# Four graph layers on eight cores: bias rows added by VectorE, gamma and beta of the layer norm folded into the next layer's weights, and a new opening

## The diff under test

The rows of bias, gamma and beta are no longer loaded broadcast to all partitions (two transfers, 128 and 512 KB); they come as one row and are spread by three one-row matmuls (`sr0` to `sr2`), which ScalarE copies out. VectorE moves the projections of layers 0, 2 and 3 out of PSUM and adds the bias row on the way (`p0c`, `v2c`, `p3c`); ScalarE's copies and GpSimd's three adds per pair are gone. The layer norm gives only the normalised value: gamma is multiplied into the weights of layer 2 by GpSimd, and beta times those weights (`bt2`) into its biases. The residual of layer 2 still needs gamma and beta: GpSimd makes it (`x2r`) in two passes. Identity, columns and scalars come as one transfer from ScalarE's queue, with the first turned x; the orders of all engines, the PSUM banks and the order of loads are new. The step `warm` (eight 128x128 matmuls on ones) stands in TensorE's order between `xt1:6` and `kb3:3`.

```diff
-ROW_PARTS = ((FC_B0, GAMMA), (GAMMA, len(ROWS)))
+ROW_PARTS = ((FC_B0, BETA), (BETA, B_FC3), (B_FC3, len(ROWS)))
 SPREAD = ("L0_gnn_q_w", "L0_gnn_k_w", "L3_gnn_w_q", "L3_gnn_w_k")
-COLUMNS = ("L2_gnn_b_q", "L2_gnn_b_k", "L1_gnn_bq", "L1_gnn_bk", "L0_gnn_fc_b", "L3_gnn_b_fc", *SPREAD)
-BQ2, BK2, BQ1, BK1, B0_COL, B3_COL, Q_W0, K_W0, W_Q3, W_K3 = range(len(COLUMNS))
+COLUMNS = ("L2_gnn_b_q", "L2_gnn_b_k", "L1_gnn_bq", "L1_gnn_bk", "L0_gnn_fc_b", "L3_gnn_b_fc",
+           "L1_gnn_beta", "L1_gnn_gamma", *SPREAD)
+BQ2, BK2, BQ1, BK1, B0_COL, B3_COL, BETA_COL, GAMMA_COL, Q_W0, K_W0, W_Q3, W_K3 = range(len(COLUMNS))
 SCALARS = ("L0_gnn_q_b", "L0_gnn_k_b", "L3_gnn_b_q", "L3_gnn_b_k", "L2_gnn_b_g")
 Q_B0, _, B_Q3, _, B_G2 = range(len(SCALARS))
 DIRECT = 2
+WARM = 8
+BETA_ROW = 16
...
-sp0:0 cst:0 p0:0 kb0:0 p0:1 pt0:0 kb0:1 cst1:0 pv0:0 comb:0 pt0:1 xt1:0 p0:2 tt1:0 xc1:0 s1:0 pv0:1 sp3:0 pt1:0
...
+cst:0 sp0:0 sr0:0 sr1:0 p0:0 sr2:0 kb0:0 p0:1 cst1:0 kb0:1 pt0:0 comb:0 pv0:0 p0:2 xt1:0 bt2:0 kb0:2 pt0:1 tt1:0
+pv0:1 xc1:0 s1:0 xt1:1 pt0:2 sp3:0 pt1:0 tt1:1 pv1:0 xc1:1 s1:1 p0:3 pv0:2 xt2:0 pt1:1 p0:4 xt1:2 pv1:1 kb0:3 kt2:0
...
+pv1:4 xt3:3 pv0:6 pv3:2 s1:5 p3:3 xt1:6 warm:0 kb3:3 tt1:6 pt1:5 xt2:4 xc1:6 pv1:5 v2:4 pt3:3 s1:6 kt2:4 pt0:7 qt2:4
...
-            load_xt(0)
-            sp.dma_start(columns[:], ins["columns"]).then_inc(s["columns_loaded"], 16)
-            sp.dma_start(ident[:], ins["ident"]).then_inc(s["ident_loaded"], 16)
             load_adj(0)
             load_xt(1)
             load_x(0)
-            load_rows(0)
...
+            def warm_up(pair):
+
+                pe.wait_ge(s["ones_done"], 1)
+                for _ in range(WARM):
+                    last = pe.matmul(bank_of("warm", pair)[:, 0:P], ones[:], ones[:], start=True, stop=True)
+                last.then_inc(drained["warm"], 1)
+
+            def spread_added_rows(part):
+                def emit(pair):
+                    pe.wait_ge(s["spread_loaded"], 16)
+                    pe.wait_ge(s["ones_done"], 1)
+                    take_bank(pe, f"sr{part}", pair)
+                    first, end = ((len(SPREAD) + i) * D for i in ROW_PARTS[part])
+                    pe.matmul(bank_of(f"sr{part}", pair)[:, 0:end - first], ones[0:1, :], spread[:, first:end],
+                              start=True, stop=True).then_inc(made[f"sr{part}"], 1)
+                return emit
...
+            def beta_products2(pair):
+
+                pe.wait_ge(s["table_loaded"], 16)
+                take_bank(pe, "bt2", pair)
+                bank = bank_of("bt2", pair)
+                for i, name in enumerate(("2q", "2k")):
+                    pe.wait_ge(s[f"weight{name}_loaded"], 16)
+                    for m in range(C):
+                        for c in range(C):
+                            first = (i * C + m) * 2
+                            pe.matmul(bank[:, first:first + 2], wide[name][:, c, m * P:(m + 1) * P],
+                                      column[:, c, BETA_COL:BETA_COL + 2], start=(c == 0), stop=(c == C - 1))
+                pe.wait_ge(s["weight2v_loaded"], 16)
+                for c in range(C):
+                    last = pe.matmul(bank[:, BETA_ROW:BETA_ROW + DX], column[:, c, BETA_COL:BETA_COL + 1].broadcast_to([P, P]),
+                                     wide["2v"][:, c, :], start=(c == 0), stop=(c == C - 1))
+                last.then_inc(made["bt2"], 1)
...
-            def copy_projection(name, dst, buffer, columns_read, last_read):
-                def emit(pair):
-
-                    ready(act, columns_read, pair)
-                    read_out(act, last_read, pair, buffer)
-                    act.activation(at(dst, pair), banks_of(name, pair)[:, :, 0:D], ACT.Copy).then_inc(drained[name], 1)
-                return emit
+            def copy_context1(pair):
...
+            act.dma_start(flat4(at(xt0, 0)), ins["x_turned"][0]).then_inc(xt_loaded[0], 16)
+            act.dma_start(table[:], ins["table"]).then_inc(s["table_loaded"], 16)
...
-                dve.memset(gate_const2[:, :, 1], 0.0)
-                dve.tensor_copy(gate_const2[:, :, 0], scalars[:, B_G2:B_G2 + 1].broadcast_to([P, G]))
-                dve.tensor_scalar(q_bias2[:], column[:, :, BQ2], HD ** -0.5, None, ALU.mult).then_inc(s["gate2_done"], 1)
+                dve.wait_ge(s["table_loaded"], 16)
+                ready(dve, made["bt2"], pair)
+                dve.wait_ge(drained["sr1"], 1)
+                bank = bank_of("bt2", pair)
+                products = bank[:, 0:4 * C].rearrange("p (i m o) -> p i m o", i=2, m=C)
+                dve.tensor_tensor(q_bias2[:], products[:, 0, :, 0], column[:, :, BQ2], ALU.add)
+                dve.tensor_tensor(k_bias2[:], products[:, 1, :, 0], column[:, :, BK2], ALU.add)
+                dve.tensor_copy(gate_const2[:, :, 1], bank[:, BETA_ROW + D + 1:BETA_ROW + DX].broadcast_to([P, G]))
+                dve.tensor_tensor(gate_const2[:, :, 0], bank[:, BETA_ROW + D:BETA_ROW + D + 1].broadcast_to([P, G]),
+                                  scalars[:, B_G2:B_G2 + 1].broadcast_to([P, G]), ALU.add)
+                dve.tensor_tensor(value_row2[:], bank[:, BETA_ROW:BETA_ROW + D], row(BV2), ALU.add).then_inc(drained["bt2"], 1)
+                dve.wait_ge(drained["bt2"], 1)
+                dve.tensor_scalar(q_bias2[:], q_bias2[:], HD ** -0.5, None, ALU.mult).then_inc(s["gate2_done"], 1)
...
+            def biased_projection(name, dst, buffer, added, row_done, columns_read, last_read):
+                def emit(pair):
+
+                    if pair == 0:
+                        dve.wait_ge(row_done, 1)
+                    ready(dve, columns_read, pair)
+                    ready(dve, made[name], pair)
+                    read_out(dve, last_read, pair, buffer)
+                    dve.tensor_tensor(at(dst, pair), banks_of(name, pair)[:, :, 0:D],
+                                      added.rearrange("p (o d) -> p o d", o=1).broadcast_to([P, G, D]), ALU.add)\
+                       .then_inc(drained[name], 1)
...
-            def scaled_deviation1(pair):
-
-                if pair == 0:
-                    dve.wait_ge(s["rows1_loaded"], 16)
+            def layer_norm1(pair):
                 ready(dve, s["mean1"], pair)
-                read_out(dve, s["x2_ready"], pair, "gam1")
+                ready(dve, s["rstd1"], pair)
+                read_out(dve, made["xt2"], pair, "x2")
+                read_out(dve, s["x2_kept"], pair, "x2")
                 for g in range(G):
-                    last = dve.scalar_tensor_tensor(out=at(gam1, pair)[:, g, :], in0=at(sum1, pair)[:, g, :],
-                                                    scalar=at(mean1, pair)[:, g, 0:1], in1=row(GAMMA),
-                                                    op0=ALU.subtract, op1=ALU.mult)
-                last.then_inc(s["gamma1"], 1)
-
-            def layer_norm1(pair):
-                ready(dve, s["rstd1"], pair)
-                ready(dve, s["gamma1"], pair)
-                read_out(dve, made["xt2"], pair, "x2")
-                read_out(dve, s["xb2"], pair, "x2")
-                for g in range(G):
-                    last = dve.scalar_tensor_tensor(out=at(x2, pair)[:, g, :], in0=at(gam1, pair)[:, g, :],
-                                                    scalar=at(rstd1, pair)[:, g:g + 1],
-                                                    in1=row(BETA), op0=ALU.mult, op1=ALU.add)
+                    last = dve.tensor_scalar(at(x2, pair)[:, g, :], at(sum1, pair)[:, g, :], at(mean1, pair)[:, g, 0:1],
+                                             at(rstd1, pair)[:, g:g + 1], ALU.subtract, ALU.mult)
                 last.then_inc(s["x2_ready"], 1)
...
-            def scale_queries2(pair):
-
-                pool.wait_ge(s["weight2q_loaded"], 16)
-                pool.tensor_scalar(wide["2q"][:, :, 0:D], wide["2q"][:, :, 0:D], HD ** -0.5, 0.0, ALU.mult, ALU.add)\
-                    .then_inc(s["scaled2q"], 1)
+            def scale_weight2(name, width, factor):
+                def emit(pair):
+
+                    ready(pool, made["bt2"], pair)
+                    for c in range(C):
+                        last = pool.tensor_scalar(wide[name][:, c, 0:width], wide[name][:, c, 0:width],
+                                                  column[:, c, GAMMA_COL:GAMMA_COL + 1], factor, ALU.mult, ALU.mult)
+                    last.then_inc(s[f"scaled{name}"], 1)
+                return emit
...
-            def input_plus_bias0(pair):
-                moved(pool, x_loaded, pair)
-                if pair == 0:
-                    pool.wait_ge(s["rows0_loaded"], 16)
-                read_out(pool, drained["pv0"], pair, "xb0")
-                pool.tensor_tensor(at(xb[0], pair), at(x0, pair), both(FC_B0), ALU.add).then_inc(s["xb0"], 1)
-
-            def input_plus_bias2(pair):
+            def both(index):
+
+                return rows[:, index:index + 1, :].broadcast_to([P, G, D])
+
+            def residual_input2(pair):
```

(114 more changed lines are left out.)

148 lines of the change are left out of this document (77 added, 71 removed), and 68 rows, old and new, of tables (BANKS, PRODUCTS, RINGS).

## The program it belongs to

```python
# layer 0 and layer 3 (same form, own weights)
proj = feats @ W + b
q, k = proj @ w_q + b_q, proj @ w_k + b_k
atten = softmax(leaky(q + k.T + (1 - adj) * -1e9))
out = atten @ proj + feats
# layer 1
attn = where(adj == 0, 0, softmax(where(adj == 0, -1e18, (x@Wq+bq) @ (x@Wk+bk).T / 16)))
z = x + (attn @ x) @ Wc
out = (z - mean(z)) * rsqrt(var(z) + 1e-5) * gamma + beta
# layer 2, 8 heads of 32
Q, K, V = x @ W_q + b_q, x @ W_k + b_k, x @ W_v + b_v
scores = Q @ K.T / sqrt(32) + a[:, None] + c[None, :] + b_g + log(adj + 1e-9)   # a = x @ w_g[:256], c = x @ w_g[256:]
out = softmax(scores) @ V + x
```

## The kernel as it stood

| what | before |
|---|---|
| time, median of 3 runs (lowest to highest) | 216.89 us (216.48 to 219.2) |
| the profiled execution: time, span of its slowest core | 216.86 us, 215.0 us |
| TensorE busy | 193.0 us (90%) |
| VectorE busy | 152.6 us (71%) |
| ScalarE busy | 157.2 us (73%) |
| GpSimd busy | 74.7 us (35%) |
| waits of TensorE from 28 to 160 us | 132 us less 125.95 us busy |
| mean granted TensorE clock, cores 0 to 3, 4 to 7 | 0.984, 0.988 |

### Profiler output for the unedited kernel

How to read it: one execution, slowest core, us unless ns; L and a number is a source line. 1 busy time by engine, 2 the same in 40 slices (tenths; PEclk the granted TensorE clock), 3 DMA queues, 4 the chain that set the end, 5 groups by cost and what they waited for, 6 DMA issues and landing times. The chain is left out here.

```text
span 215.0 us, 5646 instructions; the slowest of 8 cores (211.9 to 215.0 us)
## 1 busy us (share of the span) xinstructions
PE 193.0 (90%) x1744; PEld 171.2 (80%) x1744; DVE 152.6 (71%) x621; ACT 157.2 (73%) x550; POOL 74.7 (35%) x74
## 2 busy tenths in 40 slices
PE   2999998979989999899999999998999879797863
PEld 0788895969879899599987989997999768685741
DVE  0324539976898786989749996998579975665661
ACT  2015448647789999987899975777869999999360
POOL 0004557896625043205418510855113200220031
PEclk9999699999999999999999999999999999999995
DMA  3798800511060000052000301000010000010012
GB/s 112 183 243 273 165 19 2 124 52 49 3 122 2 3 2 5 2 108 66 2 3 2 101 0 43 11 3 0 0 52 2 5 0 3 2 49 4 0 49 98
DMA packets 10462, 10.52 MB, mean 49 GB/s; under 512 B 833, under 2 KB 9281, under 8 KB 10434
## 3 DMA queue, kind: packets, MB, share of 16 engines
q1 hardware_dynamic: 10434, 10.18, 18.4%
HBM read 8.08 MB, written 2.10 MB: 47 GB/s over the span
## 5 line engine op out<-in xcount | busy, mean ns | idle before, releaser
L737 ACT ACTIVATE te_sb<-te_sb,nmax 128x128 f32<-128x128 f32 x128 | 49.7, 396 | 1.9 <-DVE nmax L1025 1.9
L1025 DVE CUSTOM_DVE_ANT_0 te_sb<-ps,pair_bias_sb 128x128 f32<-128x128 f32 x128 | 28.7, 285 | 4.3 <-PE ps L555 4.0
L737 ACT ACTIVATION_READ_ACCUMULATOR te_sb<-te_sb,nmax 128x1 f32 x128 | 24.9, 195 | 0.0
L684 ACT ACTIVATE e_sb<-leaky_sb,nmax 128x128 f32<-128x128 f32 x48 | 18.9, 400 | 6.9 <-DVE nmax L914 4.6
L675 ACT ACTIVATE fp_sb<-ps 128x512 f32<-128x512 f32 x16 | 9.5, 591 | 17.0 <-DVE qk_sb L869 17.0
L859 DVE TENSOR_TENSOR xlo<-ps,xhi 128x512 fp32r<-128x512 f32 x24 | 16.4, 685 | 7.2 <-ACT xhi L667 7.2
L531 PE MATMUL ps<-fp_sb,pt_sb 128*128 128x256 f32 x64 | 18.7, 418 | 1.4 <-ACT pt_sb L694 0.9
L1157 POOL TENSOR_TENSOR xb_sb<-x,rows 128x512 f32<-128x512 f32 x8 | 10.4, 1304 | 26.8 <-DVE y L957 20.5
L566 PE MATMUL ps<-ident,te_sb 128*128 128x128 f32 x128 | 18.1, 275 | 1.4 <-ACT ptm_sb L717 0.9
L717 ACT ACTIVATE ptm_sb<-ps 128x512 f32<-128x512 f32 x32 | 17.9, 597 | 1.0 <-PE ps L566 0.7
L1152 POOL TENSOR_TENSOR x2b<-x,rows 128x512 f32<-128x512 f32 x8 | 10.4, 1303 | 21.4 <-DVE x L1065 19.7
(11 more groups left out here) (131 smaller groups left out, 574.5 us busy)
## 6 DMA issues: line engine op xcount, KB each, us to landing
xt<-in_x_turned SPq DMA_DIRECT2D x8, 256.0 KB, 4.8
x<-in_x SPq DMA_DIRECT2D x8, 256.0 KB, 5.4
out<-y SPq DMA_DIRECT2D x8, 256.0 KB, 2.5
adj<-in_adj SPq DMA_DIRECT2D x8, 128.0 KB, 3.6
rows<-in_rows SPq DMA_DIRECT2D x1, 512.0 KB, 10.1
w_2v<-in_W_v_and_gate SPq DMA_DIRECT2D x1, 258.0 KB, 9.6
w<-in_fc_w_t SPq DMA_DIRECT2D x1, 256.0 KB, 3.4
te_sb<-in_Wq_t SPq DMA_DIRECT2D x1, 256.0 KB, 7.5
```

What stands on the lines that cost most here:

```text
L684: last = act.activation(at(e[n], pair)[:, g, :], at(lk[n], pair)[:, g, :], ACT.Exp, bias=at(nmax[n], pair)[:, g:g + 1], accum_out=at(rsum[ ...
L737: last = act.activation(at(te2, pair)[:, j, c, g, :], at(te2, pair)[:, j, c, g, :], ACT.Exp, scale=-1.0, bias=at(nmax2, pair)[:, j, c, g:g ...
L1025: last = dve.tensor_tensor_reduce(at(te2, pair)[:, j, c, g, :], bank_of(f"sc{j}", pair)[:, (c * G + g) * P:(c * G + g + 1) * P], at(pair_b ...
```

## A guess before measuring

TensorE was taken to bound the kernel until 160 us, with ScalarE leading from 180 to 200 us. Additions of 8.8 us and savings of 8.5 us nearly cancel: 217 us, range 211 to 221.5 us.

## Measured

The kernel now needs 4.7% more time.

| what | before | after |
|---|---|---|
| median of the runs (lowest to highest) | 217.94 us (216.48 to 219.2) | 227.67 us (227.37 to 228.85) |
| ratio to before, with its 95% interval | | 1.0471 (1.0397 to 1.0545) |
| profiled execution: time, span of its slowest core | 216.86 us, 215.0 us | 227.37 us, 225.6 us |
| spans of the eight cores | 211.9 to 215.0 us | 217.7 to 225.6 us |

What follows compares the result with a forecast made beforehand.

Steps and rivals of the forecast that it cites:

- no clear change: Whole kernel: time stays within 2% of before, chance 0.59, against 0.24 for faster and 0.17 for slower.
- 5.5 us more for the opening: TensorE's opening: spreads at 4 us and products with beta at 3 us, less the 1.5 us wait for the columns.
- 5.2 us less for all behind it: After the opening: eight warm matmuls add 1.8 us; layer norm saves 1.5 us, ScalarE's copies 2.5 us, freer middle 3 us.
- The 1.5 us wait for the columns: TensorE's opening: the change takes this wait away, saving 1.5 us.
- The spreads, 4 us: TensorE's opening: three new spreads of 1280 columns, 5.2 us at the opening's pace, counted as 4 us added.
- Products with beta, 3 us: TensorE's opening: 16 small records and two calls over 258 columns add 3 us.
- The eight warm matmuls, 1.8 us: TensorE far behind the opening, nothing waiting for them: 0.22 us each, 1.8 us added.
- put on TensorE before 160 us moves the end: TensorE hardly stops from 4.1 to 160 us, so anything added in its opening or order until then moves the end.
- The savings behind the opening, 7 us: Behind the opening: layer norm 1.5 us, ScalarE's copies near the end about 2.5 us, freer queues and middle 3 us.
- ScalarE's copies and freer middle: Five ScalarE copies gone near the end, about 2.5 us; freer DMA queues and ScalarE in the middle, 3 us.
- the layer norm: On the chain: two passes of gamma and beta go, the second alone 1.51 us, one shorter pass remains; saves 1.5 us.
- The way to a faster kernel: Opening: spreads fall into time before the first x and weights land and cost nothing; then about 211 us.

## Afterwards

### Why the prediction was wrong

The forecast was no clear change, 217 us in a range of 211 to 221.5 us. Measured were 227.67 us against 217.94 us. The main cause of the 10 us is TensorE's opening, the time up to the first product with the combined weights of layer 1, which got 11.8 us longer on the slowest cores. Three one-row matmuls for the bias rows stand in it, one more block of small products (beta times the weights), and a first product that waits for a later transfer; and all of it runs at half rate for longer. The spreads are the largest part: with the rows loaded as before and all else of the change kept the kernel took 221.38 us, so 6.3 us go with the spreads and ScalarE's copies of them. The same three matmuls put alone into the kernel before made it 223.77 us in place of 218.34 us.

For the slowest cores of the two profiled executions the account is this. The opening ended at 28.0 us before and at 39.8 us after, 11.8 us later. TensorE's first matmul came at 4.1 and 6.8 us: 2.7 us. Its time at half rate was 17.5 and 26.9 us, of which half is lost: 4.7 us. The remaining 4.4 us are more work: at full rate the two large spreads took 1.88 us, the small one 0.69 us and the products with beta 2.66 us. (That is 5.2 us, so the account is good to about 1 us.) From the end of the opening on it took 187.0 us before and 185.8 us after. Of these parts the spreads were tested; the later first matmul and the products with beta are read from the timeline alone. With the spreads taken out they are what is left: by the medians of the eight cores the opening was then still 4.8 us longer than before (31.1 and 26.3 us), 2.3 us of it the later first matmul (5.9 and 3.6 us), and the time behind it 1.8 us shorter (184.6 and 186.4 us).

Sorted by place, the prediction had 5.5 us more for the opening and 5.2 us less for all behind it. Measured were 11.8 us more and 1.2 us less. So two steps failed: the price of the opening, by 6.3 us, in its term for the wait and in its term for the spreads, and the savings behind it, by 4.0 us. The wait first. In the kernel before, the spread for the logits ran from 4.11 us on for 2.07 us, and this was TensorE's next step, without a wait of its own; the 1.5 us stood on the weight load (PEld) that goes with it:

```profile
6.11 2.72 PE L397 MATMUL ps<-columns 128*128 128x2 f32 x12
```

Point by point:

- **The 1.5 us wait for the columns, booked as a saving: off by 4.2 us, the largest single term of the opening.** Two things were wrong. The wait was that of the weight load and not of the matmuls, as the line above shows, so there was nothing to save. And the change brought a loss: identity, columns and scalars now come as one table from ScalarE's queue behind 256 KB of x, and the order puts the products that need it first; the table was issued at 1.20 us, landed at 6.78 us, and TensorE's first matmul moved from 4.1 to 6.8 us. The Trainium skill, "DMA: Bandwidth & Descriptors", section "Issuing engines are not separate DMA queues", says that transfers begun by different engines run on the same 16 DMA engines and interleave. By that rule a second queue doesn't bring the table sooner, and the trace agrees: the table (78.5 KB) took 5.5 us from issue to landing where the columns (12.5 KB) had taken 3.9 us, and the DMA engines were 74% busy from 4 to 6 us and 96% from 6 to 8 us. How much of it is the table's size and how much the x ahead of it is not shown.
- **The spreads, 4 us, with the rate of the opening taken as given: off by 1.4 to 2.3 us.** The term measured 6.3 us when taken out and 5.4 us when put in alone. The prediction saw that the opening ran at half the later pace but asked only what the spreads cost themselves. On the slowest core they took 4.8 us (3.61 and 1.22 us); what they do to the moment at which the rate doubles has to be added. That moment came at 12 to 18 us before, and after the change at 17 to 19 us on four cores and at 32 to 34 us on the other four, whose opening ended at 38.1 to 39.8 us and not at 32.5 to 34.5 us. The time is that of the slowest core, so one late core is enough. How much of the 5.4 and 6.3 us is this delay is not shown exactly: 0.6 to 1.5 us lie beyond the 4.8 us, less than the intervals of the two ratios.
- **Products with beta, 3 us.** Close: from 36.80 to 39.46 us, 2.66 us at full rate.
- **The eight warm matmuls, 1.8 us.** Wrong: they fill a wait. With them moved to the front the same place of TensorE's order took 2.34 us in place of 2.36 us. So not all that is put on TensorE before 160 us moves the end.
- **The savings behind the opening, 7 us** (5.5 us for ScalarE's copies and freer middle, 1.5 us for the layer norm). The mechanisms are there, but the sum is too large. ScalarE fell from 157.2 to 146.6 us of work, and one pass of 0.41 us for each graph replaced two of 0.48 us; the 1.51 us on which the layer norm was priced was one long instruction of 16. TensorE's idle time behind the opening fell from 17.6 to 13.8 us on the slowest cores, 3.8 us, the measure of what it could gain. Its busy time grew there by 2.6 us, and the stretch got only 1.2 us shorter. Cores whose clock stayed up until close to the end needed 183.7 us against 185.9 to 186.4 us on such cores before: 2.2 to 2.7 us, the most that I can credit to folding gamma and beta and to moving the adds. The others fell for 3.4 us at a time from 198 to 204 us on, where TensorE has waits, and most of them needed about 2 us more.
- **The way to a faster kernel, that the spreads fall into time in which x and weights had not landed.** It didn't happen: with the spreads taken out the first projection started at 10.6 us and not at 14.7 us, so the data were there.

The idle time behind the opening comes from the stretches of the slowest core. Before, TensorE was busy for 125.96, 34.29 and 9.20 us of the 187.0 us. After:

```profile
39.80:160.00 120.20, 117.68 (x1111) 108.39 (x1110) 97.60 (x391) 88.68 (x313) 46.80 (x48) 1.00 0.10 31
160.00:200.00 40.00, 38.20 (x445) 34.96 (x444) 32.06 (x170) 38.09 (x150) 14.05 (x12) 1.00 0.03 9
200.00:225.60 25.60, 16.12 (x112) 12.60 (x109) 14.35 (x37) 10.91 (x39) 0.00 (x0) 0.85 0.13 42
```

The second column is TensorE's busy time: 117.68, 38.20 and 16.12 us of 185.8 us. ScalarE still stands at 38.09 of 40 us from 160 to 200 us, as before (38.11 us).

What stays open: why some cores rise early and some late with the same program. In the kernel after, matmuls of 256 columns came just before the rise on cores 0 and 6, but on core 6 two whole projections of that kind had passed without one. Neither the wait for the table nor the products with beta were tried by themselves.

### What to carry to other kernels

Work put into the opening of a kernel bound by TensorE has two prices: its own time, and what it does to the moment at which TensorE gets its full rate. Read both from the trace of every core, by the duration of a known matmul and not only by the clock column, and count the slowest core. A transfer that is saved is no gain when the matmuls that replace it stand on the bound engine ahead of the first real product. Matmuls in front of the opening can bring the full rate early without keeping it: with 20 of them the kernel before kept it on four cores, the changed kernel on none. And before a wait is booked as a saving, look whether the matmuls stood still in it or only the weight loads.
